# Graph network kernel: counts by halves of a group running up to twelve groups ahead, products in even shares, matmuls repeated

## The diff under test

Counts go by halves of a group. In slots 2, 4, ..., 48 a third half is counted beside the usual two, so that from slot 48 on the counts are twelve groups ahead and the last twelve slots count nothing. Chunks 5 and 6 (HELD) are left out of the plan's sums and are put, pair by pair, into those last slots, straight into the banks of the end. The room of a slot for products is 0 up to slot 19, then 15, 24 and 36 matmuls instead of 36 throughout, and a sum may open with 8 pairs instead of 12. The products of a slot are split into two portions. The large count matmul is issued twice, and the feature matmuls one or more times more, in slots whose columns fall short of BUSY; the first features are issued 14 times. Some steps of a node block move to other places of a slot.

```diff
--- before.py
+++ after.py
@@ -53,7 +53,7 @@
 
 
 NODE_SLOT = [last_group(q) + 1 for q in range(BLOCKS)]
-READY = 3
+READY = 4
 SLOTS = NODE_SLOT[-1] + READY
 BLOCK_OF_SLOT = {s: q for q, s in enumerate(NODE_SLOT)}
 
@@ -83,27 +83,37 @@
 
 
 FILL = 36
-LEAST = 12
+LEAST = 8
 LATER = 4
 
 
-EXTRA_FROM, EXTRA_EACH, EXTRAS = 8, 4, 0
+
+EXTRA_FROM, EXTRA_EACH, EXTRAS = 2,2,24
 
 
 def counted_in():
 
-    found, at = [], 0
+    halves = [(v, h) for v in range(GROUPS) for h in range(2)]
+    found = []
     for u in range(GROUPS):
-        n = 2 if u >= EXTRA_FROM and (u - EXTRA_FROM) % EXTRA_EACH == 0 and u < EXTRA_FROM + EXTRAS * EXTRA_EACH else 1
-        found.append(list(range(at, min(at + n, GROUPS))))
-        at = min(at + n, GROUPS)
+        extra = EXTRA_FROM <= u < EXTRA_FROM + EXTRAS * EXTRA_EACH and (u - EXTRA_FROM) % EXTRA_EACH == 0
+        found.append(halves[:2 + extra])
+        del halves[:2 + extra]
     return found
 
 
 COUNTED = counted_in()
-COUNT_SLOT = {v: u for u, vs in enumerate(COUNTED) for v in vs}
+COUNT_SLOT = {v: u for u, halves in enumerate(COUNTED) for v, _ in halves}
 HOLD_FROM = COUNT_SLOT[GROUPS - 1] + 1
-HELD = ()
+HELD = (5, 6)
+
+
+
+ROOMS = [(20, 15), (60, 24), (80, 36)]
+
+
+def room_of(u):
+    return max((v for v in ROOMS if v[0] <= u), default=(0, 0))[1]
 
 
 def plan():
@@ -113,7 +123,7 @@
     sums, fill = [], [[] for _ in range(GROUPS)]
     now, todo = None, []
     for u in range(GROUPS):
-        room = FILL
+        room = room_of(u)
         held = sorted(((d, b) for d, b in left if d // ZONES in HELD and u >= HOLD_FROM
                        and NODE_SLOT[b] + READY <= u), key=lambda p: p[::-1])[:room // PARTS]
         fill[u] += [(None, pair) for pair in held]
@@ -141,6 +151,25 @@
 
 
 SUMS, FILLERS, LEFT = plan()
+
+
+
+BUSY, FIRST_FEATURES = 5000, 13
+
+
+def repeats():
+    counts, features = [0] * GROUPS, [0] * GROUPS
+    for u in range(GROUPS - 4):
+        tiles = 2 * len(COUNTED[u])
+        lacking = BUSY - tiles * (CCOLS + BLOCKS) - GEDGES - 2 * GROUP * 2 * WIN - PARTS * BLOCK * len(FILLERS[u])
+        if lacking > GEDGES:
+            counts[u] = 1
+            lacking -= tiles * CCOLS
+        features[u] = max(0, -(-lacking // GEDGES))
+    return counts, features
+
+
+COUNTS_AGAIN, FEATURES_AGAIN = repeats()
 EVICT = {}
 for s in SUMS:
     EVICT.setdefault(s.evict_slot, []).append(s)
@@ -727,15 +756,13 @@
                     pe.wait_ge(copied, TILES)
                 node_z(pe, q)
 
-        def node_act_begin(act, u):
-            for q in at_slot(u, 3):
-                node_mid(act, q)
-
         def node_act_relu(act, u):
             for q in at_slot(u, 2):
                 node_turned(act, q)
 
         def node_act_end(act, u):
+            for q in at_slot(u, 3):
+                node_mid(act, q)
             for q in at_slot(u, 2):
                 node_hi(act, q)
             for q in at_slot(u, 1):
@@ -744,17 +771,19 @@
                 node_relu(act, q)
 
         def node_dve_begin(dve, u):
+            for q in at_slot(u, 4):
+                node_lo(dve, q)
+
+        def node_dve_early(dve, u):
             for q in at_slot(u, 3):
-                node_lo(dve, q)
-
-        def node_dve_hots(dve, u):
+                node_rest(dve, q)
+                node_res(dve, q)
+
+        def node_dve_late(dve, u):
             for q in at_slot(u, 1):
                 node_moments(dve, q)
 
         def node_dve_end(dve, u):
-            for q in at_slot(u, 2):
-                node_rest(dve, q)
-                node_res(dve, q)
             for q in at_slot(u, 1):
                 node_norm(dve, q)
 
@@ -877,13 +906,13 @@
             return mm
 
         def edges_pe(pe):
-            def features(u):
+            def features(u, times):
                 k, e0 = u // 2 % 2, u % 2 * GEDGES
                 if u % 2 == 0:
                     pe.wait_ge(ef_in[k], 16 * len(FEATURE_PARTS) * (u // 4 + 1))
                 if u:
                     pe.wait_ge(sum_done, u)
-                for j in range(GROUP):
+                for j in list(range(GROUP)) * times:
                     mm = nc.tensor.matmul(psE[:, j * D:(j + 1) * D], ef[0:STACK, k, e0 + j * P:e0 + (j + 1) * P],
                                           wc[:, :], start=True, stop=True)
                 mm.then_inc(e_done, 1)
@@ -901,26 +930,32 @@
                                           start=(j == 0), stop=(j == GROUP - 1))
                 mm.then_inc(p_done, 1)
 
-            def counts(u, of):
-                own = [ob[:, u % 2, j, :] for j in range(GROUP - 1)] + [ob_last[:, u % BUFS, :]]
-                ahead = [ob_last[:, (u - 1) % BUFS, :]] + own[:-1]
-                if of[0] == 0:
-                    pe.wait_ge(ob_done, u + 1)
-                    pe.wait_ge(mvc_done, u + 1)
-                for j in of:
-                    t = u * GROUP + j
+            def counts(v, h, times):
+                own = [ob[:, v % 2, j, :] for j in range(GROUP - 1)] + [ob_last[:, v % BUFS, :]]
+                ahead = [ob_last[:, (v - 1) % BUFS, :]] + own[:-1]
+                pe.wait_ge(ob_done, 2 * v + h + 1)
+                pe.wait_ge(mvc_done, 2 * v + h + 1)
+                for j in (2 * h, 2 * h + 1):
+                    t = v * GROUP + j
                     if t >= 2:
                         pe.wait_ge(copied, t - 1)
                     pe.wait_ge(mv_done, t + 1)
-                    nc.tensor.matmul(psA[j % 2], own[j], mv[:, u % 2, j, :], start=True, stop=False,
-                                     skip_group_check=True).then_inc(mv_used, 1)
+                    for _ in range(times):
+                        mm = nc.tensor.matmul(psA[j % 2], own[j], mv[:, v % 2, j, :], start=True, stop=False,
+                                              skip_group_check=True)
+                    mm.then_inc(mv_used, 1)
 
                     nc.tensor.matmul(psA[j % 2].rearrange("p (a w) -> p a w", w=CWIN)[:, :, 0], ahead[j],
-                                     mvc[:, u % 2, j, :], start=False, stop=True, skip_group_check=True)\
+                                     mvc[:, v % 2, j, :], start=False, stop=True, skip_group_check=True)\
                         .then_inc(a_done, 1)
 
-            def fill(u):
-                for s, (d, b) in FILLERS[u]:
+            def begun(u):
+
+                opens = [n for n, (s, pair) in enumerate(FILLERS[u]) if s is not None and pair == s.pairs[0]]
+                return min([len(FILLERS[u]) // 2] + opens)
+
+            def fill(products_of):
+                for s, (d, b) in products_of:
                     if s is None:
                         pe.wait_ge(lo_done, b + 1)
                         add_pairs(pe, [(d, b)])
@@ -934,21 +969,21 @@
                     if (d, b) == s.pairs[-1]:
                         mm.then_inc(sum_mm, 1)
 
-            features(0)
+            features(0, 1 + FIRST_FEATURES)
             for u in range(GROUPS):
-                for v in COUNTED[u][:1]:
-                    counts(v, (0, 1))
+                for v, h in COUNTED[u][:1]:
+                    counts(v, h, 1 + COUNTS_AGAIN[u])
                 if u:
                     sums(u - 1)
-                for v in COUNTED[u][:1]:
-                    counts(v, (2, 3))
+                for v, h in COUNTED[u][1:2]:
+                    counts(v, h, 1 + COUNTS_AGAIN[u])
+                fill(FILLERS[u][:begun(u)])
                 node_pe_counts(pe, u)
-                for v in COUNTED[u][1:]:
-                    counts(v, (0, 1))
-                    counts(v, (2, 3))
+                for v, h in COUNTED[u][2:]:
+                    counts(v, h, 1 + COUNTS_AGAIN[u])
                 if u + 1 < GROUPS:
-                    features(u + 1)
-                fill(u)
+                    features(u + 1, 1 + FEATURES_AGAIN[u])
+                fill(FILLERS[u][begun(u):])
                 node_pe_end(pe, u)
             sums(GROUPS - 1)
 
@@ -967,20 +1002,21 @@
                     .then_inc(evicted[s.bank], 1)
 
         def edges_dve(dve):
-            def one_hots(v):
-                k = v % 2
+            def one_hots(v, h):
+                k, tiles = v % 2, range(2 * h, 2 * h + 2)
                 if v >= 2:
-                    dve.wait_ge(a_done, GROUP * (v - 1))
-                for j in range(GROUP):
+                    dve.wait_ge(a_done, GROUP * (v - 1) - 1 + h)
+                for j in tiles:
                     own = ob[:, k, j, :] if j < GROUP - 1 else ob_last[:, v % BUFS, :]
                     t = v * GROUP + j
                     ins = nc.vector.tensor_scalar(own, iota_ps[:, 0:BLOCK], b_key[:, t:t + 1], None, ALU.is_equal)
                 ins.then_inc(ob_done, 1)
-                nc.vector.tensor_tensor(mvc[:, k, :, :],
-                                        iota_ps[:, 0:BLOCKS].unsqueeze(1).to_broadcast([P, GROUP, BLOCKS]),
-                                        c_key[:, v * GROUP:(v + 1) * GROUP].unsqueeze(2)
```

(51 more changed lines are left out.)

## The program it belongs to

```python
# 3125 nodes of 128 features, 53125 edges sorted by dst
e = (edge_feat @ We1 + be1) @ We2 + be2
msg = relu(e + x[src])
pooled = segment_sum(msg, dst)
h = (1.0 + eps) * x + pooled
h = relu(bn(h @ Wm1 + bm1, g1, b1, m1, v1)) @ Wm2 + bm2
x = layernorm(x + bn(h, g2, b2, m2, v2))
out1 = x @ W1.T + b1
aggr = segment_sum(x[src], dst)
x = layernorm(x + out1 + aggr @ W2.T + b2)
```

## Where the time went without the edit

| | |
|---|---|
| median of 3 runs | 572.9 us (572.44 to 575.07) |
| the profiled execution | 573.99 us, span 572.2 us |
| PE, PEld busy | 492.5 us (86%), 396.0 us (69%) |
| VectorE (DVE) busy | 441.5 us (77%) |
| ScalarE (ACT) busy | 328.2 us (57%) |
| GpSimd (POOL) busy | 395.6 us (69%) |
| mean granted TensorE clock | 0.864 |

### Profiler output for the unedited kernel

How to read it: one execution, slowest core, us unless ns; L and a number is a source line. 1 busy time by engine, 2 the same in 40 slices (tenths; PEclk the granted TensorE clock), 3 DMA queues, 4 the chain that set the end, 5 groups by cost and what they waited for, 6 DMA issues and landing times.

```text
span 572.2 us, 14423 instructions
## 1 busy us (share of the span) xinstructions
PE 492.5 (86%) x4288; PEld 396.0 (69%) x4288; DVE 441.5 (77%) x1717; ACT 328.2 (57%) x817; POOL 395.6 (69%) x423
## 2 busy tenths in 40 slices
PE   1189999999999798988979998988989998989994
PEld 0056777777778566866766776866867877867894
DVE  4599777868877979787887788788878797887462
ACT  1177657656665666566655666556656556555353
POOL 6777777777777777777777777777777777775000
PEclk9999999975558787789987798869978889889797
DMA  7623333233323233333332333233332333331022
GB/s 237 172 74 83 85 81 91 74 93 87 87 77 91 75 84 92 86 80 88 84 90 74 94 84 82 77 86 83 86 87 75 87 85 82 84 82 46 1 58 58
DMA packets 74336, 48.98 MB, mean 86 GB/s; under 512 B 53474, under 2 KB 67229, under 8 KB 74125
## 3 DMA queue, kind: packets, MB, share of 16 engines
q0 software_dynamic: 13312, 27.23, 17.0%
q1 hardware_dynamic: 60941, 20.77, 14.8%
HBM read 36.12 MB, written 1.60 MB: 66 GB/s over the span
## 4 chain that ended last, share of the span: by engine, by line
POOL 40%; PE 32%; issue 16%; DVE 5%; ACT 3%; DMA 2%; SPq 1%; DVEq 0%; ACTq 0%
POOL work L808 34%; PE ps L843 12%; PE ps L900 7%; POOL AT L808 6%; PE ps L915 5%; PE ps L887 2%; ACT AT L1054 2%; PE ps L604 2%; PE ps L622 1%; PE ps L667 1%; DMA bases<-in_first 1%; DVE work L987 1%; DVE work L977 1%; DVE work L1021 1%; PE ps L918 1%
## 5 line engine op out<-in xcount | busy, mean ns | idle before, releaser
L808 POOL DMA_INDIRECT work<-in_x,idx x336 | 318.5, 948 | 103.6 <-issue 100.9
L1054 ACT CAST AT<-ps 128x350 f32 x416 | 197.0, 473 | 83.3 <-PE ps L918 44.5
L915 PE MATMUL ps<-work 128*128 128x350 f16 x416 | 141.1, 379 | 30.2 <-ACT AT L1054 14.7
L987 DVE TENSOR_SCALAR work<-ps,work 128x350 f16<-128x350 f16 x416 | 136.1, 387 | 1.6 <-issue 1.6
L900 PE MATMUL ps<-work 128*128 128x39 f32 x672 | 111.3, 323 | 5.1 <-issue 4.6
L900 PEld LDWEIGHTS ps<-work 128*128 128x128 f32 x672 | 103.6, 235 | 16.2 <-issue 11.9
L843 PE MATMUL ps<-AT 128*128 128x128 bf16 (+1 forms) x1575 | 113.0, 233 | 0.4 <-DVE AT L695 0.4
L915 PEld LDWEIGHTS ps<-work 128*128 128x128 f16 x416 | 55.3, 133 | 75.5 <-ACT AT L1054 36.4
L843 PEld LDWEIGHTS ps<-AT 128*128 128x128 f16 (+1 forms) x1575 | 104.3, 106 | 0.8 <-DVE AT L695 0.6
L808 POOL DMA_INDIRECT AT<-in_x,idx x80 | 76.0, 950 | 24.4 <-issue 23.5
L977 DVE TENSOR_SCALAR work<-ps,work 128x128 f16<-128x128 f16 x416 | 88.2, 273 | 4.9 <-issue 4.9
(11 more groups left out here) (122 smaller groups left out, 471.4 us busy)
## 6 DMA issues: line engine op xcount, KB each, us to landing
work<-work SPq DMA_DIRECT2D x312, 32.0 KB
work<-in_x,idx POOLq DMA_INDIRECT x336, 2.4
work<-in_efT SPq DMA_DIRECT2D x52, 64.0 KB
hT<-in_xT SPq DMA_DIRECT2D x1, 1600.0 KB, 11.4
xb<-in_x SPq DMA_DIRECT2D x25, 64.0 KB
out<-work SPq DMA_DIRECT2D x6, 256.0 KB
AT<-in_x,idx POOLq DMA_INDIRECT x80
AT<-in_rows SPq DMA_DIRECT2D x1, 512.0 KB, 4.1
```

The lines of the kernel that those rows point to most:

```text
L808: pool.indirect_dma_start(gathered_tile(u, j)[0:n, :], None, x, bass.IndirectOffsetOnAxis(idx[0:n, t:t + 1], 0))\
L915: nc.tensor.matmul(psA[j % 2], own[j], mv[:, u % 2, j, :], start=True, stop=False, skip_group_check=True).then_inc(mv_used, 1)
L987: nc.vector.tensor_scalar(mv[:, k, j, :], iota_ps[:, 0:CCOLS], m_key[:, t:t + 1], None, ALU.is_equal).then_inc(mv_done, 1)
L1054: nc.scalar.copy(AT[:, :, bass.ds(base[j], CWIN)], psA[j % 2].rearrange("p (a w) -> p a w", w=CWIN)).then_inc(copied, 1)
```

## On the chip

The kernel now needs 4.3% more time.

The changed kernel takes 598.9 us (595.62 to 601.57, 4 runs) against 573.62 us beside it: ratio 1.0428, 95% interval 1.0394 to 1.0461. It is slower by about 25 us; faster was forecast.

A forecast was written before the change was run, and what follows sets the result against it. The prediction took GpSimd's gathers to pace the edge loop, so added work there would be free; 7 us from fewer products behind the last gather plus perhaps 1 us from lighter last groups gave 565.5 us, range 560 to 574.

The forecast's parts named there:

- GpSimd sets the pace before the change: Edge loop: GpSimd's gathers fill 45.4 us of every 60 us, and the other engines are on average less than full.
- The forecast's step from there: Edge loop: repeats and spread products cost nothing as long as no engine other than GpSimd becomes full.
- VectorE named as the engine that gets tight: Loop up to slot 48: 0.75 us more per slot, up to 0.2 us for splitting; VectorE from 84% to close to 100%.
- The buffers absorb a few us: Loop up to slot 48: gathers run four to eight groups ahead, absorbing a few us of lag, caught up from slot 49.
- The forecast's worst case: Slots 10 to 48: VectorE or TensorE sets the pace, lagging 0.4 us a slot; 15 us lost, 580 us; slower 0.15.
- The repeats: Edge loop: matmuls issued again cost nothing while no other engine is full; TensorE with them might become the pace.
- The gain behind the last gather: After the last gather: 7 us gained from fewer products, and perhaps 1 us more from last groups free of counts.
- 7 from fewer products: Behind the last gather: 180 to 240 of 405 products left; 16 to 17 of 23.7 us remain, VectorE's output work about 16.
- 1 from lighter last slots: Last groups of the loop, free of counts, may give 1 us more.
- the second term: Behind the last gather: a shorter end, 7 us and perhaps 1 us more, 8 gained.
- the first: Loop up to the last gather: no delay of the gathers expected, as buffers should absorb the few us of lag.

## Afterwards

### Why the prediction was wrong

**The main cause.** The change cost 25 us (573.6 to 598.9 us, ratio 1.0428, interval 1.0394 to 1.0461) because the third count half in every second slot up to 48 lengthened a serial chain between TensorE and ScalarE. The largest piece of it that a run took out alone was ScalarE's register loads, made once for each half. Slots 0 to 48 took 5.40 us where they had taken 4.70 us. GpSimd may gather only as far ahead as there are free buffers. Before, it came to that limit with as little as 1.7 us to spare, and after the change it had to wait, 34.5 us in all against 2.1 us. With the third halves and the held chunks taken out, and all repeats left in, the kernel took 577.6 us (ratio 1.0055). With everything left in but one register load a slot in place of two or three, it took 583.8 us (1.0186). With that and the third half behind the features in TensorE's order, it took 579.1 us (1.0071).

**GpSimd sets the pace before the change: right.** It spent the same 45.4 us of every 60 us on gathers and waited 2.1 us for buffers. The forecast's step from there failed: that more work costs nothing as long as no other engine becomes full. After the change no engine was full in slots 2 to 48; VectorE was busy 50.4 of 60 us between 170 and 230 us, as before. The slots were longer all the same, because each step waited for another engine's. Shares of busy time don't bound a slot whose operations depend on each other.

**VectorE named as the engine that gets tight: wrong for this kernel.** The forecast counted 0.95 us more VectorE work a slot and came to nearly 100%. It was 0.67 us more (3.86 to 4.53 us in slots 2 to 48), 84% of the longer slot. With VectorE's one-hot matrices of the third halves left out, the kernel took 600.9 us (1.0407, interval 1.0316 to 1.0498), no less than with them. Only with the register loads and the order both mended was VectorE close to full, 4.48 of 4.89 us.

**ScalarE's register loads: overlooked.** The forecast costed only instructions that the profile counts as busy. The loads are not among them, and the diff changed them from one load of four values (308 ns) to two or three loads of two values (493 ns each), ahead of the first copy of a slot. In all they went from 32 to 103 us of ScalarE's queue. In one slot with three of them the first copy stood behind 1.72 us of idle time marked "issue". One load a slot took 0.40 us a slot off the loads and 0.39 us off the slots, and some 14 us off the kernel.

**The buffers absorb a few us: wrong in size.** A ring of buffers, eight groups and later four, can hide a lag only up to the margin that it has left. In the kernel before, the gather of group 47 started 1.7 us after the sum that frees its buffer, and that was its least margin. Here each of the 48 slots was 0.70 us longer, 34 us in all, and the last gather started 31.4 us later. From slot 48 on the slots did catch up some (4.49 us a slot up to slot 60, against 4.90 us before), but the gathers could not, as they had been back to back before: from group 50 to the last one they took 265.5 us, against 265.3 us. The forecast's worst case had this form (a lag of 0.4 us a slot, 580 us), but blamed VectorE or TensorE and was given too small a chance and size.

**The repeats: rightly thought harmless, but as little shown to help.** Without them the kernel took 603.7 us (1.0488, interval 1.0439 to 1.0536), which overlaps the interval with them.

**The gain behind the last gather: right in its sum, by luck.** 8 us were forecast, 7 from fewer products and 1 from lighter last slots. From the start of the last gather to the end it is 40.1 us against 48.7 us, 8.6 us less. The parts came out otherwise. From the last gather to the first product behind the loop it is 11.8 us instead of 17.6 us, 5.8 us less where 1 us was forecast; with the third halves and the held chunks taken out it was 18.4 us. The products took 17.5 us instead of 23.2 us, since 306 matmuls were left and not 180 to 240, and what follows them took 10.8 us instead of 7.9 us, since VectorE's output work for a chunk of four blocks now stands there. So the 7 us were 2.8 us. TensorE went on setting the pace during the products: VectorE still waited 6.5 us for them. The 306 matmuls took 57 ns each (17.49 us in all), at a granted clock of 1.00. The Trainium skill states 55.6 ns for back-to-back matmuls of 128 columns at the 2.4 GHz level ("TensorE: Matmul & The Clock Gate", section "Wait — 56ns, not 53.3ns?"); the trace agrees within 3%.

**The sum.** 22.8 us more span is 31.4 us of later gathers less 8.6 us of shorter end. The forecast had the second term and set the first to nothing.

**What stays open.** With one load a slot and the third half behind the features, the last gather is still 10.4 us later than before. The slots are then 4.89 us long, and VectorE's 4.48 us in them make it the likely limit; no run tests that, and none separates ScalarE's copies of the third halves from the rest of the chain. The change also lets the ring narrow from eight to four groups at group 32 instead of 40. No run puts that back alone; by the traces it matters little, since GpSimd's wait before group 50, which ends at 285.7 us, comes where the ring is of four in both kernels, and VectorE waited for no gather between 190 and 285 us.

### What to carry to other kernels

When work is added to a loop that one engine paces, compare the length of the dependent chain with that engine's period, and not the busy shares with 100%. Then look in the trace for the least margin between the freeing of a buffer and its next use: a ring of buffers hides a lag up to that margin, and slots that stay longer cost the rest in full. When a loop body is split into smaller calls, count what each call does outside the busy time, register loads above all: "ACTq" in the chain of waits and idle time that ends in "issue" show them. Load the addresses of a slot together rather than two at a time, and in fours that start at a multiple of four where that can be had (0.31 us here, against 0.92 us for four that start two further on).

### What the runs showed of the hardware that wasn't expected

A load of two values into registers took longer than a load of four: median 493 ns (208 loads, shortest 482) against 308 ns (104 loads, longest 380) on ScalarE. A load of one value on VectorE took 306 ns. The time hung on where a load starts as well as on how many values it has, as the kernel with one load a slot shows: four values took 304 to 323 ns (56 loads) when the first stands at a multiple of four, and 906 to 937 ns (12 loads) when it stands two further on; six values took 755 to 796 ns and 1327 to 1434 ns in the same two places (12 loads each). The kernel with one load a slot and the third half behind the features shows the same four steps. Why this is so was not tried.
